# A decoder layer on eight cores: weight pieces at other places in the transfer queue, and epsilon set by another engine

## The edit

The eight weight pieces stood one behind each move of units 6 to 13. Now the pieces stand behind the moves of units 6, 7 (two), 8, 9, 11, 12 and 13, and none behind unit 10. The order of the pieces is the same. Epsilon is set by GpSimd ahead of its other small constants; VectorE no longer sets it.

```diff
-W1_AFTER, W2_AFTER = UNITS[6:10], UNITS[10:14]
-W1_PIECE, W2_PIECE = E * HID // len(W1_AFTER), E // len(W2_AFTER)
+W_PIECES = [(w, piece) for w in (1, 2) for piece in range(4)]
+W_AFTER = {6: (0, 1), 7: (1, 3), 8: (3, 4), 9: (4, 5), 11: (5, 6), 12: (6, 7), 13: (7, 8)}
+W1_PIECE, W2_PIECE = E * HID // 4, E // 4
...
-                if u in W1_AFTER:
-                    piece = W1_AFTER.index(u)
-                    cols = slice(piece * W1_PIECE, (piece + 1) * W1_PIECE)
-                    sp.dma_start(w1[:, cols], w1_d[:, cols]).then_inc(w1_in, 16)
-                if u in W2_AFTER:
-                    piece = W2_AFTER.index(u)
-                    experts = slice(piece * W2_PIECE, (piece + 1) * W2_PIECE)
-                    sp.dma_start(w2[:, experts, :, :], w2_d[:, experts, :, :]).then_inc(w2_in, 16)
+                for w, piece in W_PIECES[W_AFTER[u.n][0]:W_AFTER[u.n][1]] if u.n in W_AFTER else ():
+                    if w == 1:
+                        cols = slice(piece * W1_PIECE, (piece + 1) * W1_PIECE)
+                        sp.dma_start(w1[:, cols], w1_d[:, cols]).then_inc(w1_in, 16)
+                    else:
+                        experts = slice(piece * W2_PIECE, (piece + 1) * W2_PIECE)
+                        sp.dma_start(w2[:, experts, :, :], w2_d[:, experts, :, :]).then_inc(w2_in, 16)
...
+            pool.memset(eps[:, :], LN_EPS).then_inc(eps_set, 1)
             pool.memset(minus_half[:, :], -0.5).then_inc(one_set, 1)
...
-            v.memset(eps[:, :], LN_EPS).then_inc(eps_set, 1)
```

More of the change, by code:

```diff
@@ L599, in hidden @@
                 if n == 0:
-                    pe.wait_ge(w1_in, 16 * len(W1_AFTER))
+                    pe.wait_ge(w1_in, 16 * 4)
                     pe.wait_ge(max_read, len(UNITS))
@@ L613, in expert_out @@
                 if n == 0:
-                    pe.wait_ge(w2_in, 16 * len(W2_AFTER))
+                    pe.wait_ge(w2_in, 16 * 4)
                 if n >= len(ps_expert):
```

## What the kernel has to compute

```python
x = _layernorm(x + _L0_attn_ref(x, W_DKV, W_UK, W_UV, W_UQ, W_O))
x = _layernorm(x + _L0_xattn_ref(x, ctx_1024, w_q, w_k, w_v, w_o))
x = _layernorm(x + _L0_ffn_ref(x, Wg, W1, W2))
# attention: 16 heads of 8, softmax(q k^T / sqrt(8)) v, then W_O
# experts:
h = jnp.square(jax.nn.relu(jnp.einsum('td,edh->teh', xt, W1)))   # W1: 8 x 128 x 256
y = jnp.einsum('teh,ehd->ted', h, W2)                            # W2: 8 x 256 x 128
out = jnp.einsum('te,ted->td', combine, y)
```

## Where the time went without the edit

| what | value |
|---|---|
| median of 3 runs | 82.46 us (82.32 to 83.03) |
| the profiled execution: its time | 83.06 us |
| the profiled execution: span of its slowest core, core 1 | 81.4 us |
| spans of cores 0 to 7 | 80.1, 81.4, 79.4, 79.7, 81.1, 80.3, 79.6, 80.1 us |
| granted TensorE clock of cores 0 to 7 | 0.994 to 1.000 of full |
| busy: TensorE, VectorE, ScalarE, GpSimd | 88%, 71%, 59%, 40% |
| 16 moves, issue to landing: least, median, most | 1.6, 1.7, 3.9 us |
| 8 weight pieces, issue to landing: least, median, most | 3.2, 3.5, 5.3 us |
| issue of the piece behind move 11, cores 0 to 7 | 1.01, 2.55, 1.15, 0.82, 1.55, 0.71, 1.35, 0.79 us |
| instruction fetches on queue q8, whole span | 6 packets, 0.6% of 16 transfer engines |
| memset of epsilon on VectorE | 0.06 us, at 4.80 us |
| memset of minus_half on GpSimd | 0.11 us |
| GpSimd idle ahead of its first spread, at 8.11 us | 0.91 us |
| TensorE idle ahead of the keyed scores of unit 11 | 0.79 us |
| first use of the first and of the second weight | 59.8 and 63.7 us |

### Its profile

How to read it: one execution, slowest core, us unless ns; L and a number is a source line. 1 busy time by engine, 2 the same in 40 slices (tenths; PEclk the granted TensorE clock), 3 DMA queues, 4 the chain that set the end, 5 groups by cost and what they waited for, 6 DMA issues and landing times.

```text
span 81.4 us, 2088 instructions; the slowest of 8 cores (79.4 to 81.4 us)
## 1 busy us (share of the span) xinstructions
PE 71.3 (88%) x721; PEld 48.4 (59%) x721; DVE 57.8 (71%) x134; ACT 48.0 (59%) x115; POOL 32.3 (40%) x80
## 2 busy tenths in 40 slices
PE   3999997988889797889989699999999999999900
PEld 1325755744556554644646355567589999999800
DVE  5972987876677169999586777997117894978870
ACT  1415373357277682175967496888895524779910
POOL 7895778867635427778006572001000020002000
PEclk9999999999999999999999999999999999999999
DMA  1889500064004400044150241300000000000011
GB/s 13 253 132 328 196 1 1 0 252 146 1 3 128 105 28 8 12 103 119 40 128 5 78 142 39 110 29 0 1 0 8 0 0 0 0 0 8 0 32 32
DMA packets 3593, 5.05 MB, mean 62 GB/s; under 512 B 992, under 2 KB 1504, under 8 KB 3584
## 3 DMA queue, kind: packets, MB, share of 16 engines
q1 hardware_dynamic: 3392, 4.84, 20.7%
q10 hardware_dynamic: 192, 0.08, 0.4%
HBM read 3.71 MB, written 0.13 MB: 47 GB/s over the span
## 4 chain that ended last, share of the span: by engine, by line
PE 55%; DVE 24%; issue 5%; DMA 5%; ACT 4%; POOL 3%; DVEq 0%; POOLq 0%; SPq 0%; ACTq 0%
PE ps_key L474 11%; DVE neg_max L1093 11%; PE ps_u L496 8%; PE ps_score L606 8%; PE ps_score L459 5%; DMA q_spread<-max_rows 5%; PE ps_score L429 4%; DVE acc L1158 4%; PE ps_key L620 3%; PE ps_key L576 3%; PE ps_score L620 2%; POOL probs L361 2%; PE ps_x L504 2%; ACT probs L835 2%; PE ps_x L525 1%
## 5 line engine op out<-in xcount | busy, mean ns | idle before, releaser
L1093 DVE TENSOR_REDUCE neg_max<-ps_score 128x4 fp32r<-128x2048 f32 (+2 forms) x16 | 26.0, 1626 | 6.0 <-PE ps_score L459 5.7
L835 ACT ACTIVATE probs<-ps_key 128x512 f32<-128x512 f32 x44 | 24.6, 596 | 7.6 <-PE ps_key L474 6.9
L474 PE MATMUL ps_key<-q_spread,k_cross 128*128 128x512 f32 x32 | 12.7, 460 | 0.8 <-DMA q_spread<-max_rows 0.8
L312 POOL TENSOR_TENSOR rstd<-var_eps,minus_half 128x1 f32<-128x1 f32 x5 | 2.8, 553 | 24.3 <-DVE var_eps L1115 24.1
L341 POOL TENSOR_SCALAR q_spread<-q_cross 32x128 fp32r<-32x128 f32 x32 | 9.3, 291 | 7.8 <-issue 4.3
L496 PE MATMUL ps_u<-probs,v_cross 128*32 128x128 f32 x256 | 9.9, 278 | 0.1
L606 PE MATMUL ps_score<-x2T,w 128*128 128x128 f32 x64 | 8.6, 276 | 0.0
L361 POOL TENSOR_SCALAR_AFFINE_SELECT probs<-probs 128x512 f32<-128x512 f32 x8 | 5.8, 728 | 6.6 <-ACT probs L835 6.5
L496 PEld LDWEIGHTS ps_u<-probs,v_cross 128*32 128x32 f32 x256 | 6.1, 109 | 3.6 <-issue 1.6
L474 PEld LDWEIGHTS ps_key<-q_spread,k_cross 128*128 128x128 f32 x32 | 5.5, 187 | 4.3 <-issue 1.5
L606 PEld LDWEIGHTS ps_score<-x2T,w 128*128 128x128 f32 x64 | 7.9, 192 | 0.0
(11 more groups left out here) (131 smaller groups left out, 113.1 us busy)
## 6 DMA issues: line engine op xcount, KB each, us to landing
w<-w_dram SPq DMA_DIRECT2D x8, 256.0 KB, 3.5
k_cross<-kc_hi SPq DMA_DIRECT2D x2, 256.0 KB, 2.5
cross_pack<-cross_pack_dram SPq DMA_DIRECT2D x1, 384.0 KB, 6.7
x_pack<-x_pack_dram SPq DMA_DIRECT2D x1, 256.0 KB, 3.2
ctxT_in<-ctx_dram SPq DMA_DIRECT2D x1, 256.0 KB, 6.0
w_k_cross<-w_k_cross_dram SPq DMA_DIRECT2D x1, 256.0 KB, 6.2
k_cross<-ones SPq DMA_DIRECT2D x1, 256.0 KB, 5.0
q_spread<-max_rows SPq DMA_DIRECT2D x16, 2.0 KB, 1.7
```

Source lines behind the costliest of these rows:

```text
L474: mm(ps_key[:, KEY_BANK[s], :], (k_cross if u.cross else k_own)[:, u.j, u.order[c] * P:(u.order[c] + 1) * P], q_spread[:, u.t, u.j, :], st ...
L835: nc.scalar.activation(probs[:, s % PROB_BUFS, :], ps_key[:, KEY_BANK[s], :], ACT.Exp, scale=SCALE)\
L1093: v.tensor_reduce(out=neg_max[:, u.n, 0:ROW:MAX_STEP], in_=ps_score[:, :, 0:u.keys], axis=AX.X, op=ALU.max, negate=True).then_inc(max_read, 1)
```

## Measured

Faster: a run takes 0.59% less time than it did.

The changed kernel takes 82.03 us (median of 20 runs, 81.56 to 83.03) against 82.50 us for the kernel before, timed beside it. The ratio is 0.9941, with a 95% interval of 0.9919 to 0.9963: 0.49 us faster, clear of the noise, and under 1%. Timed a second time on another occasion it gave 0.9918 (0.9879 to 0.9958).

The account below looks back on a forecast made before the run. In the cross-attention TensorE was taken as nearly the limit, its scores waiting for moves of maxima. Move 11's stall gives -0.8 us where full, counted as 0.6 us, other terms small or zero: 81.8 us, range 81.2 to 82.6 us.

Parts of the forecast that it names:

- the likeliest class: Whole kernel: time within 1% of before, chance 0.57, against 0.33 for faster and 0.10 for slower by over 1%.
- The step on epsilon: Setting epsilon: leaves VectorE 0.06 us, adds about 0.1 us to GpSimd, which has 0.9 us of slack; counted as zero.
- The step on move 11: Cross-attention, unit 11: without the piece behind move 10, move 11 takes some 2 us, not 3.87; 0.6 us counted.
- How the fetch was slowed: Near move 11: piece, instruction fetch and move share one transfer engine; fetch took 2.6 us, should take 1 us.
- The row on the piece's landing: Profile rows 3: weight piece behind move 10 took 5.3 us to land, against a median of 3.5 us.
- nothing waits behind move 7: First extra piece's place: it goes out near 26.2 us, move 8 only at 32.66 us, so nothing there waits.

## Review

### Why the prediction was right, and where it was not

The forecast was 81.8 us, 0.66 us less than 82.46 us, within 81.2 to 82.6 us. Measured were 82.03 us, 0.49 us less in the paired timing. The range, the direction and the likeliest class, within 1%, held. The reasons held only in part: one main term was missing, and the term that made up the forecast brought nothing by itself. That the forecast came within 0.23 us of the measured time was luck in good part.

In what follows, a move is the 2 KB transfer of one unit's row maxima, for which TensorE's keyed scores of that unit wait, and a piece is a quarter of an expert weight, 256 KB.

**The main cause of the outcome** is that VectorE has one instruction fewer ahead of the cross-attention's third query stacking, the VectorE instruction that makes the queries for unit 12's scores. That closes a gap of 0.36 us in which VectorE stood still at 42 us with its inputs ready, shortens the stacking itself by 0.04 us, and brings VectorE's next maxima, unit 12's, 0.38 us forward (median of the cores), as they wait for the scores that TensorE makes from this stacking. With epsilon still on VectorE but set after this place, and the weight pieces untouched, the kernel took 0.9945 of the time before (0.9913 to 0.9977). With the whole change and a spare memset in epsilon's old place it took 1.0029 (0.9993 to 1.0065). The moved pieces alone took 1.0010 (0.9972 to 1.0047). Epsilon on GpSimd with the pieces untouched gave 0.9981 and 0.9982, each with an interval that reaches 1.0017, but the mean span of its eight cores, first to last instruction, fell by 0.33 us (0.23 to 0.44) and 0.21 us (0.04 to 0.38). In every trace the gap is there on all eight cores or on none, and it follows this one count.

**The step on epsilon failed.** The prediction set it to zero, because 0.06 us of VectorE and 0.1 us of GpSimd were off the chain. As work that was right. It did not ask what the shift of VectorE's instruction stream does, though the trace of before shows the idle time as "issue", with nothing to wait for, on a stretch that TensorE waits for. In place of zero the runs show 0.45 us (0.19 to 0.72) with epsilon merely set later on VectorE.

**The step on move 11 was right in direction and mis-sized.** It said that the piece behind move 10 slows an instruction fetch that holds one transfer engine, that move 11 waits for it, and counted 0.6 us. In the traces with a piece behind move 10, 13 of 24 cores had move 11 landing more than 2.9 us after issue; without it, 2 of 32. But with only the pieces moved the time rose by 0.08 us (0.39 us more to 0.23 us less). VectorE's gap was still there, and late moves 14 came on top, on three of eight cores by over a microsecond. And in the profiled execution of the change the slowest core was just the one that still had 3.39 us. TensorE's wait there was 0.69 us, against 0.79 us on the slowest core before; it had not gone.

**How the fetch was slowed was also read too narrowly.** The fetch on queue q8 near move 11 took 2.52 us on the slowest core before, but only 0.90 to 1.66 us on the other seven, and on three of those move 11 took over 3.5 us all the same. A second fetch, of 8 KB on queue q14, runs there too. On all 15 cores with move 11 above 2.9 us the move landed 0.7 to 1.2 us after the end of the later of the two fetches, which was q14's on seven of them. What the missing piece behind move 10 changes is mostly when the q8 fetch begins: 0.36 to 0.55 us ahead of move 11 on 31 of 32 cores, where with the piece there it began between 0.14 us ahead and 1.02 us behind on 23 of 24.

**The two parts meet at one place.** In the traces the maxima of unit 13 begin at the later of two times (one core of 56, held elsewhere, is half a microsecond later): 1.26 to 1.27 us after move 11 has landed, or 4.3 us after its issue with VectorE's gap and 3.9 us without. So by these traces the gap costs 0.39 us on a core where move 11 lands within 2.6 us of its issue, and nothing on a core where it takes over 3.0 us. Epsilon on GpSimd alone leaves four of eight cores with move 11 above 3.0 us, and the slowest core sets the time: 0.9982. Pieces alone leave the gap: 1.0010. Together: 0.9941 and 0.9918. One trace does not fit this account of the 0.9982: with epsilon later on VectorE, five of eight cores had move 11 above 3.0 us, and the ratio was 0.9945.

**The row on the piece's landing was misread.** The 5.3 us was ascribed to the piece behind move 10. By its semaphore records that one landed after 3.72 us; the piece with 5.3 us is the one behind move 11, whose issue alone was held for 2.55 us. The issue goes with the q8 fetch: before, on all eight cores, it ended 0.35 to 0.37 us after the end of that fetch, however long the fetch took (0.9 to 2.5 us).

**The prediction said that nothing waits behind move 7, where the extra piece went. That was true of move 8 and not of move 7 itself.** Move 8 took 1.63 to 1.69 us in all eight-core traces. Move 7 itself landed late with the change, 2.1 to 3.6 us in the first trace, which cost nothing. In the second trace it took 5.20 us on one core and TensorE idled 1.38 us. This goes with the instruction added to GpSimd more than with the second piece: in all four kernels where GpSimd sets epsilon, the 8 KB fetch on queue q14 began 0.96 to 1.49 us after move 7's issue, and move 7 took over 2.5 us on 22 of 32 cores, 6 of them in the kernel without the second piece. In the other three the fetch began 2.8 to 4.9 us after, and move 7 took over 2.5 us on 2 of 24.

What stays open: why epsilon later on VectorE gains 0.0036 more than epsilon on GpSimd with the pieces as before. The intervals overlap, and the late move 7 in the second of the two is one possible reason, only argued. Open too is why late moves 14 come with the moved pieces and the gap together (8 of 16 cores), and hardly with the gap alone (one core of eight before, 2.3 us) or the moved pieces alone (none of 16).

### What to carry to other kernels

Idle time of an engine that the profile puts down to "issue", of the same length on every core, can be a property of the instruction stream: count the instructions ahead of it, move one harmless instruction across the place, and time that before anything else. A small transfer that TensorE waits for can be held up beside an instruction fetch; here that became rarer (2 of 32 cores against 13 of 24) without a bulk transfer ahead of the move with the least slack. Where two causes end in the same wait, one of them alone may gain nothing, as the pieces did here. And where the slowest of several cores sets a noisy time, the mean span of all cores shows an effect sooner.

### What the runs showed of the hardware

VectorE paused for 0.36 us at the 60th of its recorded instructions in the three kernels with the gap. In the four without it, the 60th was a reduction that waited for TensorE anyway, so a pause at the same place would not show there. An instruction fetch of 8 KB on queue q14 began 0.83 to 1.28 us after move 11's issue in every trace, in kernels with and without the pause. That the pause is VectorE crossing from one block of instructions to the next is argued from this and was not tried by itself. The Trainium skill, in "Runtime: NRT & Kernel Launch", section "Instruction fetch mechanics", says that each engine's sequencer streams its instructions in blocks over its own queue and that a crossing is mostly hidden. The traces agree that instructions are fetched as the program runs (16,384 bytes at a time on q8 and 8,192 on q14). If the pause is such a crossing, they differ on the cost: the measured 0.36 us is in full view on all eight cores.

The 16 parts of a move land apart. In the change's trace, core 0, fifteen of move 11's had landed 1.86 us after issue and the last came at 3.39 us, 1.0 us after the end of the 8 KB fetch that ran beside it. The Trainium skill, in "DMA: Bandwidth & Descriptors", section "Queues, rings and completion order", says that each transfer engine takes turns between its queues, one packet at a time. The trace agrees in so far as one part of sixteen was late beside a fetch of 1.1 us while the others were not; no run here shows the turns themselves.

Queue q8's fetch of 16 KB took 0.88 us at its fastest and 2.52 us beside a weight piece, and 8 KB on q14 took 0.31 to 3.30 us.
